# VectorE's order in each slot: seeds of planes 1 and 2 before or behind the turned y

## The diff under test

In every slot but the last ones VectorE runs `seeds(u + 1)` ahead of `turn_y(u)`, where it ran it behind. The instructions, their operands and their waits are the same, and no other engine's program changes. The last two turns and the seeds of the last unit keep their places. The diff, cut to one slot of each kind:

```diff
+            seeds(1)
             turn_y(0)
-            seeds(1)
             planes_low(3)
             planes_high(3)
             box_pairs(0, 0)
...
+            seeds(4)
             turn_y(3)
-            seeds(4)
             planes_low(6)
...
             for n in range(2, N_IMG):
                 u = GROUPS * n
+                seeds(u - 1)
                 turn_y(u - 2)
-                seeds(u - 1)
...
+                seeds(u)
                 turn_y(u - 1)
-                seeds(u)
...
+                seeds(u + 1)
                 turn_y(u)
-                seeds(u + 1)
...
+                seeds(u + 2)
                 turn_y(u + 1)
-                seeds(u + 2)
```

More of the change, by code:

```diff
@@ L595, in _ @@
             box_pairs(0, 0)
+            seeds(2)
             turn_y(1)
-            seeds(2)
             box_fours(0, 0)
@@ L601, in _ @@
             planes_high(4)
+            seeds(3)
             turn_y(2)
-            seeds(3)
             box_last(0, 0)
@@ L620, in _ @@
             box_fours(0, 3)
+            seeds(5)
             turn_y(4)
-            seeds(5)
             box_last(0, 3)
@@ L629, in _ @@
             max_half(0, 2)
+            seeds(6)
             turn_y(5)
-            seeds(6)
             box_fours(1, 0)
```

## What the kernel has to compute

```python
# x: (8, 128, 64, 64) f32, four groups of 32 channels
t1 = p1_w * x
t2 = x + t1
t4 = relu(x)
t5 = unfold(x, 3, 7, pad 1 and 3)                      # 21 taps per channel
t7 = einsum('oc,nchw->nohw', p7_w, t4)
t8 = unfold(t7, 1, 5, dilation 3, pad 6)
t12 = (x[:, :, None] - t8).mean(2)
t10 = einsum('ngihw,goi->ngohw', grouped t2, grouped p10_w)
t11 = einsum('nck,nmk->ncm', t1, t5) / sqrt(h * w)
t13 = einsum('ncm,nmk->nck', t11, t10) / sqrt(c * 21)
out = maximum(t13, t12)
```

## Where the time went without the edit

| | |
|---|---|
| median of 3 runs | 411.43 us |
| profiled execution | 410.26 us, span 408.5 us |
| granted TensorE clock | 0.994 |
| PE busy | 392.9 us (96%) |
| DVE busy | 337.6 us (83%) |
| ACT busy | 249.1 us (61%) |
| chain that ended last | PE 81%, DMA 6%, DVE 5%, ACT 4% |
| `turn_y`, L528, x64 | 42.0 us, mean 694 ns |
| `y_times_t1`, L798, x512 | 59.3 us |

### Profiler output for the unedited kernel

How to read it: one execution, slowest core, us unless ns; L and a number is a source line. 1 busy time by engine, 2 the same in 40 slices (tenths; PEclk the granted TensorE clock), 3 DMA queues, 4 the chain that set the end, 5 groups by cost and what they waited for, 6 DMA issues and landing times.

```text
span 408.5 us, 10377 instructions
## 1 busy us (share of the span) xinstructions
PE 392.9 (96%) x4104; PEld 171.7 (42%) x4104; DVE 337.6 (83%) x395; ACT 249.1 (61%) x714; POOL 84.7 (21%) x71
## 2 busy tenths in 40 slices
PE   7997989999999999999999999999999999999895
PEld 2221563433733364333733356333833337332551
DVE  5987987999998897979979798879979799857822
ACT  1035529676376773767566771767656773766971
POOL 0442000622022221222022220222222220222300
PEclk9999999999999999999999999999999999999997
DMA  8999506976657939479477758479385774344114
GB/s 319 406 412 408 222 1 231 399 253 216 194 218 257 329 141 363 128 271 353 132 281 249 260 207 293 137 277 361 131 337 175 253 289 153 133 132 129 53 50 157
DMA packets 28705, 95.09 MB, mean 233 GB/s; under 512 B 3312, under 2 KB 3568, under 8 KB 28656
## 3 DMA queue, kind: packets, MB, share of 16 engines
q1 hardware_dynamic: 28656, 94.42, 63.4%
HBM read 77.63 MB, written 16.78 MB: 231 GB/s over the span
## 4 chain that ended last, share of the span: by engine, by line
PE 81%; DMA 6%; DVE 5%; ACT 4%; issue 2%; SPq 1%; DVEq 0%; ACTq 0%
PE ps_y L715 35%; PE ps_p L737 13%; PE ps_y L798 13%; PE ps_t L737 12%; PE ps_y L726 7%; DMA xn<-x_nat 4%; DMA xw<-x_conv 2%; ACT t L324 2%; DVE box L555 1%; PE ps_y L737 1%; ACT base L266 1%; DVE ps_y L515 1%; DVE pair_sum L538 1%; DVE box L546 1%; SPq L164 0%
## 5 line engine op out<-in xcount | busy, mean ns | idle before, releaser
L715 PE MATMUL ps_y<-v_planes,u_planes 64*64 64x512 f32 x1536 | 193.7, 596 | 3.5 <-DVE ps_y L518 1.8
L236 POOL TENSOR_TENSOR t1T<-t1T,p1T_sb 128x512 f32<-128x512 f32 x60 | 77.5, 1315 | 280.6 <-PE ps_y L726 245.4
L324 ACT ACTIVATE t<-xn,p_plus 128x64 f32<-128x64 f32 x512 | 128.0, 335 | 0.0
L737 PE MATMUL ps_p<-box,p_fifth 64*64 64x512 f32 x464 | 119.5, 591 | 2.1 <-DVE box L555 1.7
L737 PE MATMUL ps_t<-t,aT 64*64 64x512 f32 x448 | 116.0, 593 | 1.0 <-ACT t L324 0.9
L715 PEld LDWEIGHTS ps_y<-v_planes,u_planes 64*64 64x64 f32 x1536 | 57.0, 132 | 117.7 <-issue 95.1
L266 ACT ACTIVATE base<-ps_p 128x512 f32<-128x512 f32 x58 | 34.6, 597 | 82.3 <-PE ps_p L737 81.8
L798 PEld LDWEIGHTS ps_y<-t1T,yT 128*128 128x128 f32 x512 | 57.8, 192 | 6.5 <-issue 5.7
L569 DVE TENSOR_TENSOR base<-ps_t,base 128x512 f32<-128x512 f32 x56 | 38.5, 687 | 26.4 <-PE ps_t L737 26.4
L798 PE MATMUL ps_y<-t1T,yT 128*128 128x128 f32 x512 | 59.3, 277 | 0.0
L528 DVE STREAM_TRANSPOSE yT<-ps_y 128x512 f32<-128x512 f32 x64 | 42.0, 694 | 15.2 <-PE ps_y L726 15.2
(11 more groups left out here) (42 smaller groups left out, 151.3 us busy)
## 6 DMA issues: line engine op xcount, KB each, us to landing
xw<-x_conv SPq DMA_DIRECT2D x64, 627.0 KB, 7.9
xn<-x_nat SPq DMA_DIRECT2D x32, 512.0 KB, 4.5
t1T<-x_pix SPq DMA_DIRECT2D x32, 512.0 KB, 7.4
out<-base SPq DMA_DIRECT2D x64, 256.0 KB, 5.9
u_planes<-w_tiles SPq DMA_DIRECT2D x4, 672.0 KB, 9.1
p1T_sb<-p1T SPq DMA_DIRECT2D x1, 128.0 KB, 12.0
p_sb<-p7T SPq DMA_DIRECT2D x1, 64.0 KB, 12.1
p_sb<-p SPq DMA_DIRECT2D x1, 32.0 KB, 12.3
```

Source lines behind the costliest of these rows:

```text
L236: nc.gpsimd.tensor_tensor(part, part, p1T_sb[:, e, :].unsqueeze(1).broadcast_to([P, 4, C]), ALU.mult).then_inc(t1_ready, 1)
L324: last = nc.scalar.activation(t2[:, h, W * r:W * (r + 1)], xn[:, f, at:at + W], ACT.Copy, scale=p1_plus[:, 8 * h + r:8 * h + r + 1])
L715: last = nc.tensor.matmul(dst[TILE * pair:TILE * pair + TILE, :], weights_of(rows_of(half), u, weights, TILE * k, TILE), data_of(rows_of(h ...
L737: last = nc.tensor.matmul(dst[cols, 0:data.shape[-1]], weights[rows, cols], data[rows, :], start=start, stop=False, skip_group_check=True)
```

## Forecast, written ahead of the run

The prediction took TensorE to bound the kernel (392.9 of 408.5 us busy), so the order costs only where TensorE waits. It summed 411.4 + 2.8 (first image) + 1.3 (later images) + 0.5 (outputs, boxes) = 416.0 us, range 412.5 to 418.5.

## On the chip

New time over old: 1.0088, so slower.

The changed kernel takes 414.08 us (median of 20 runs, 412.33 to 417.66) against 410.91 us (median of 20 runs, 408.55 to 413.68): a ratio of 1.0088, 95% interval 1.0063 to 1.0114. It is slower by 3.2 us by the medians and by 3.6 us by the ratio (2.6 to 4.7 us by its interval). The profiled execution took 415.91 us with a span of 414.1 us.

The account below looks back on a forecast made before the run.

Parts of the forecast that it names:

- The main cause: Last turn before the multiplication of y and t1, now behind ScalarE's copy and two seeds: its deadline moves; first image pays most.
- The first multiplication of y and t1 3.8 us late, 1.04 us of it given back, 2.8 us net: First image: seeds (1.4 us) and turn (1.3 us) follow the copy, turn ends near 50.9; 2.8 us net loss.
- 0.6 us for this box: Slot before the first image's late turn: box_last, behind seeds and turn, comes about 0.6 us later and pushes ScalarE's copy.
- 0.2 us in each of six later images, 1.3 us: Later images: copy ends at 192.37, turn at 195.15, so the multiplication starts some 0.2 us late; 1.3 us in all.
- 0.17 us from the end of the turn to the multiplication: Later images: time assumed between the turn's end at 195.15 and the first weight load of the multiplication.
- Outputs and boxes 0.7 us later in each slot, inside their slack, 0.5 us added: Every slot: finished outputs and boxes come 0.7 us later, just inside slack of 0.2 to 1 us; 0.5 us added.
- The way to no loss: Later slots' slack absorbs the first stall and earlier seeds close small hidden TensorE gaps, ending at 411 us; no separate chance.
- Earlier seeds of units 1 and 2 gain nothing: Units 1 and 2: seeds come 0.75 us sooner, but TensorE's gain ends at the transfer ScalarE awaits until 35.20.
- the start of the sum, 411.4 us: Whole kernel: the time before the change, to which the predicted losses were added.

## Review

### Why the prediction was right, and where its sizes were off

The prediction said 416.0 us with a range of 412.5 to 418.5 us; 414.08 us lies in it. It gave 0.55 to a loss of over 1% and 0.42 to within 1%; the loss was 0.88%, so the outcome that it held less likely came true.

- **The main cause.** It said that the new order costs where the last turn of an image is a deadline for the multiplication of y and t1, and that the first image pays most, since its turn would stand behind ScalarE's late copy and two seeds. That held. In the first image the turn ended at 51.30 instead of 47.53 us, and TensorE waited 3.11 us for it. With this one swap undone (of unit 3, the last of image 0) and all others kept the kernel took 412.01 us, ratio 1.0026, where the whole change has 414.08 us, ratio 1.0088: the swap is worth 2.1 us of 3.2 us by the medians, 2.5 us of 3.6 us by the ratios. With it alone the trace shows the multiplication 3.18 us later and 1.04 us of a wait for the box given back, again 2.1 us. The times of that kernel, 416.08 us, ratio 1.0112, do not measure the swap, for nine of its ten runs had a mean granted clock of 0.983 to 0.989 and the kernel before had a median of 0.995; why is not known.
- **The first multiplication of y and t1 3.8 us late, 1.04 us of it given back, 2.8 us net.** It started 3.66 us late and the wait of 1.04 us for the box vanished as said. Of the 3.66 us, 0.50 us came from the slot before, where the box finished late and TensorE waited 0.37 us for it; the prediction had 0.6 us for this box. The net was larger in the trace: the work behind it started 4.18 us late, because the multiplication took 9.04 us instead of 7.41. The granted clock fell to half behind the wait. The prediction had no term for that, and this is the step that failed in the trace. With the wait filled by 3.17 us of other multiplications it took 7.41 us in one profiled execution, but so it did in one of three with the wait unfilled, so that the wait alone does not decide it. In the times the clock weighs little: the mean granted clock of the timed runs was 0.9933 for the changed kernel and 0.9942 and 0.9936 in two sets for the kernel before, an estimated 0.1 to 0.4 us at the 0.45 us for each 0.001 that the runs of the kernel before show.
- **0.2 us in each of six later images, 1.3 us.** Mis-sized: 0.06 to 0.10 us each, 0.5 us in all. The sum had 0.17 us from the end of the turn to the multiplication; it was 0.06 us (turn ended 200.14, multiplication started 200.20). The 0.17 us had been read from one place of the kernel before (turn ended 47.53, multiplication started 47.70), where TensorE was busy with the step before until 47.7 and did not start on the turn alone.
- **Outputs and boxes 0.7 us later in each slot, inside their slack, 0.5 us added.** Nearly so: behind the first image a wait grew in one place only, at the box of image 1, from 0.47 to 1.14 us, 0.67 us. With the last turn of every image put back and the new order kept in the other slots the kernel took 411.17 us, ratio 1.0000 (0.9972 to 1.0027).
- **The way to no loss, that later slots take up the first stall.** They did not: the last multiplication of y and t1 started 5.37 us late where the first had started 3.66 us late.
- **Earlier seeds of units 1 and 2 gain nothing.** Right: TensorE finished planes and y 0.17 us earlier in the slot of unit 3 (it started that at 34.07 instead of 34.24), and behind it waited for the seeds again until 40.04 (before 40.24), since ScalarE's work stood behind a transfer that arrived at 35.00 (before 35.20). The 0.20 us are those of the transfer.
- **Why 414.1 and not 416.0.** The terms without a clock come to 0.5 + 3.16 - 1.04 + 0.67 + 0.5 = 3.8 us, near the timed 3.2 to 3.6 us, where the forecast had 2.8 + 1.3 + 0.5 = 4.6 us. They are, in this order, the late box in the first image, the late turn there, the box wait given back, the box of image 1 and the later images. The 0.8 us between the two sums is the term of the later images. Another 0.5 us is the start of the sum, 411.4 us, where 20 runs of the kernel before have a median of 410.9 us. The last 0.6 us are less than the times can tell (the loss is 2.6 to 4.7 us by the interval). The spans of the two traces are 5.6 us apart, more than the times: the profiled execution of the changed kernel took 1.8 us more than its median, that of the kernel before 0.7 us less than its own, and the falls of the clock and the last stores differ from one execution to the next; a second profile of the changed kernel was 3.6 us longer than that of the kernel before (412.1 against 408.5 us).

Why the turn cannot slip into VectorE's idle time: it waited 1.35 us for ScalarE's copy in the slot of the late turn, until 48.66, while the finished y lay ready. The Trainium skill, "TensorE: Matmul & The Clock Gate", section "Architectural detail: the array is 16× 32×32, not 1× 128×128", says that VectorE takes its instructions strictly in order; the 34.1 us of such idle time in the changed kernel, 3.8 us before, agree with it.

### What to carry to other kernels

Before two pieces of an engine's work are swapped, ask for each who waits for it and how soon. Here the seeds had about 1.5 us of slack in a usual slot; the turn had 2.05 us in the slot of a later image where it is a deadline (it ended at 193.04, the multiplication started at 195.09), which the new order just used up, and 0.17 us in the first image. The mean load of VectorE (83%) shows none of this. Put first what is ready first: the order seeds, then turn makes the engine stand idle for another engine's copy with ready work behind it. Look apart at the first round, where the other engines are late: one swap in it cost some 2.1 us of the 3.2 to 3.6 us of the whole change. And before two kernels are compared by their times, compare the mean granted clocks of their runs too: the kernel with a single swap looked dearer here than the whole change, and by an estimate 4.5 of its 5.7 us went with its clock.

### What the runs showed of the hardware that was not expected

- A wait of TensorE of 1.7 to 3.1 us was followed in some executions, and not in others, by about 3 us at half the granted clock, which cost 1.4 to 1.6 us. Behind the wait ahead of 40 us the clock fell in two of eight profiles (0.55 and 0.64 granted), behind the 3.1 us wait ahead of the first multiplication in two of three that had that wait (multiplication 9.04 and 8.78 us, 7.41 us in the third, where it had fallen at 40 us). What decides between them is open.
- The end of the program has such a fall too, in three of eight profiles: from the start of the last multiplication of y and t1 to the end these took 24.98, 25.02 and 25.37 us, four without it 23.68 to 23.76 us. The eighth, the changed kernel's first profile, took 25.25 us without a fall, for its end came 4.3 us behind VectorE's last instruction instead of 2.8 us. Such differences of 1.3 us are as large as the terms studied here, so traces were compared at fixed steps and not by their spans.
- The time of one and the same kernel went with its mean granted clock, though that is close to full in every run: 27 runs of the kernel before go from 408.48 us at 0.999 to 413.87 us at 0.988.
- Where TensorE waited for a turn, its first multiplication started 0.06 us behind the turn's end (51.30 to 51.36, 200.14 to 200.20).
